# One attention step reordered: score tiles together, value product and denominators side by side, denominators inverted through 32x32 turns

## The chip, the cores and the metric

One core of one Trainium2 chip. The metric is the device time of one execution of the whole kernel, in microseconds; lower is better.

## The reference, cut to what matters

A gated cross-attention layer and a feed-forward layer on 4 batches of 1024 tokens, width 512, in fp32. The change lies in the attention (16 heads of 32):

```python
qh, kh, vh = proj(q, w_q, b_q), proj(k, w_k, b_k), proj(v, w_v, b_v)
scores = jnp.einsum('bhsd,bhtd->bhst', qh, kh) / np.sqrt(D_K)
attn = jax.nn.softmax(scores, axis=-1)
out = jnp.einsum('bhst,bhtd->bhsd', attn, vh)
```

## The kernel before, in words

Four passes follow one another, each a block of its own in which every engine runs its own program and waits on semaphores that are written by hand: `project_pass`, `attend_pass`, `merge_pass`, `feed_pass`. Only `attend_pass` is changed.

It works in *halves*: four heads (one group `g`) and 512 query tokens of one batch. There are 8 halves a batch and 32 in all. A half has 8 *steps*, one for each 128 keys, so there are 256 steps. What a step `s` does on TensorE (PE):

- `scores` (L672) twice, p = 0 and 1: two matmuls each, keys stationary, into the PSUM pairs `st_ps[0]` and `st_ps[1]`. ScalarE (ACT) takes the exponential of each pair into `probs` (L556).
- `scores_for_max` (L655) four times: score tiles of a half that comes 8 tiles and more later, of which only each row's maximum is wanted. They go to two PSUM banks in turn, `sm_ps[0]` and `sm_ps[1]`. VectorE (DVE) reduces each tile (L590) and then adds to `sm_read`; a tile's load on PE waits for the `sm_read` of the tile two before it, which had the same bank. Below the four tiles of a step are M0 to M3; M0 and M2 go to `sm_ps[0]`, M1 and M3 to `sm_ps[1]`.
- `weigh_v` (L686): the product of the probabilities of the step before with the values, four heads at a time, each on 32 columns of the array, into `o_ps`.
- `weigh_ones` (L709): the same form with a matrix of ones, on pairs of `probs` that GpSimd (POOL) has added (L522), which sums the denominators into `den_ps`.

Every 8th step is a *turn* (`s % 8 == 6`): the maxima of the next half are complete, DVE makes `mneg` of them (L594), PE turns it (`turn_maxima`, L660, into `sm_ps[1]`), DVE splits it in two (L600, L602), and SP sends it to the rows of `qs` that the next half's scores need. M1 waits for that split.

After a half ACT copies the numerators (L562) and the denominators (L566, `read_denominator`) out of PSUM, DVE inverts the 512 columns of denominators in eight pieces of 64, one a step (L611), and POOL multiplies (L527) and SP stores. PE's first `weigh_ones` of the next half waits for `den_read`.

Of the kernel before, what the change touches and what calls it, by code (L numbers as in the profile page):

```python
# [29 lines left out]
P = 128  # L30
# [3 lines left out]
DH = D // HEADS  # L34
# [5 lines left out]
NT = 512  # L40
# [317 lines left out]
def attend_pass(nc, q_hi, q_lo, k_hi, k_lo, v_in, oT):  # L358
# [15 lines left out]
    KT = SEQ // P  # L374
    QT = NT // P
    HALVES = SB * GROUPS
    BSTEPS = KT * HALVES
    PAIRS = BSTEPS // 2
# [5 lines left out]
    ONES_LAG = 4  # L384
    N2 = NT // 2
    QK_LOADS = 3 * (SB + 1)
    with ExitStack() as ctx:
        m = Mem(nc, ctx, "att")
# [10 lines left out]
        m_lo = m.sb("m_lo", [GH * QT, P], F32R)  # L399
        o_raw = [m.sb(f"o_raw{i}", [P, NT]) for i in range(2)]  # L400
        den = [m.sb(f"den{i}", [P, NT]) for i in range(2)]
        o_fin = [m.sb(f"o_fin{i}", [P, NT]) for i in range(2)]
        st_ps = [ctx.enter_context(nc.psum_tensor(f"att_st{i}", [P, 2, NT], F32)) for i in range(2)]
        sm_ps = [m.ps(f"sm{i}") for i in range(2)]
        o_ps = m.ps("o")
        den_ps = m.ps("den")
# [15 lines left out]
        ones_done = m.sem("ones_done")  # L422
        o_read = m.sem("o_read")
        den_read = m.sem("den_read")
        inv_done = m.sem("inv_done")
        o_done = m.sem("o_done")
        o_stored = [m.sem(f"o_stored{i}") for i in range(2)]
        block = ctx.enter_context(nc.Block())
# [11 lines left out]
        def exists(b, n, per_batch):  # L440

            return not isinstance(b, int) or per_batch * b + n < per_batch * BATCH
# [61 lines left out]
        @block.gpsimd  # L504
        def _(pool):
            nc.gpsimd.memset(ident[:], 0.0).then_inc(consts, 1)
            pool.wait_ge(consts, 1)
            nc.gpsimd.affine_select(out=ident[:], in_=ident[:], compare_op=ALU.not_equal, fill=1.0,
                                    base=0, pattern=[[-1, P]], channel_multiplier=1).then_inc(consts, 1)
            nc.gpsimd.memset(ones[:], 1.0).then_inc(consts, 1)  # L510
            for g in range(GROUPS):
                pool.wait_ge(consts, 3 + g)
                nc.gpsimd.memset(ks[g][STACK:MROWS].bitcast(F32), 1.0).then_inc(consts, 1)
            pool.sem_inc(o_done, 2)
            pool.sem_inc(sum_done, 2)

            def add_pair(b, q):

                pool.wait_ge(ones_done, PAIRS * b + q + 1)
                pool.wait_ge(exp_done, 2 * BSTEPS * b + 4 * q + 6)  # L520
                slot = 2 * q % PS
                nc.gpsimd.tensor_tensor(psum[q % 2][:], probs[:, slot], probs[:, slot + 1], ALU.add).then_inc(sum_done, 1)  # L522

            def normalise(b, h):
                pool.wait_ge(o_stored[h % 2], DMA * (GROUPS * b + h // 2 + 1))
                pool.wait_ge(inv_done, HALVES * b + h + 1)
                nc.gpsimd.tensor_tensor(o_fin[h % 2][:], o_raw[h % 2][:], den[h % 2][:], ALU.mult).then_inc(o_done, 1)  # L527

            BEFORE = 10
            def batch(b):  # L530
                for q in range(BEFORE, PAIRS + BEFORE):
                    if q % 4 == BEFORE % 4:
                        normalise(b, (q - BEFORE) // 4)
                    if added(b, q):
                        add_pair(b, q)

            for q in range(BEFORE):
                add_pair(0, q)
            with pool.Fori(0, BATCH - 1) as b:
                batch(b)  # L540
            batch(BATCH - 1)

        @block.scalar
        def _(act):
            act.sem_inc(exp_done, 2)
            act.sem_inc(o_read, 1)
            act.sem_inc(den_read, 1)

            def exps(b, s):
                for p in range(2):  # L550
                    act.wait_ge(st_done, 2 * BSTEPS * b + 2 * s + p + 1)
                    if p == 0:

                        act.wait_ge(pv_done, BSTEPS * b + s + 1)
                        act.wait_ge(sum_done, PAIRS * b + s // 2 + 1)
                    nc.scalar.activation(probs[:, s % PS, 2 * p:2 * p + 2], st_ps[p][:], ACT.Exp,  # L556
                                         scale=SCALE).then_inc(exp_done, 1)

            def read_numerator(b, h):
                act.wait_ge(pv_done, BSTEPS * b + KT * (h + 1) + PS)  # L560
                act.wait_ge(o_done, HALVES * b + h + 1)
                nc.scalar.copy(o_raw[h % 2][:], o_ps[:]).then_inc(o_read, 1)  # L562

            def read_denominator(b, h):
                act.wait_ge(ones_done, PAIRS * b + KT // 2 * (h + 1) + 2)
                nc.scalar.copy(den[h % 2][:], den_ps[:]).then_inc(den_read, 1)  # L566

            def step(b, s):
                if exists(b, s, BSTEPS):
                    exps(b, s)  # L570
                if s >= KT and s % KT == 0:
                    read_numerator(b, s // KT - 1)
                if s >= KT and s % KT == ONES_LAG - 1:
                    read_denominator(b, s // KT - 1)

            for s in range(4):
                step(0, s)
            with act.Fori(0, BATCH - 1) as b:
                for s in range(4, BSTEPS + 4):
                    step(b, s)  # L580
            for s in range(4, BSTEPS + 4):
                step(BATCH - 1, s)

        @block.vector
        def _(dve):
# [16 lines left out]
                nc.vector.tensor_tensor(m_lo[:], sm_ps[1][0:GH * QT, 0:P], m_hi[:].bitcast(F32),  # L602
                                        ALU.subtract).then_inc(m_lo_done, 1)

            E8 = NT // KT

            def invert(b, h, e):

                if e == 0:
                    dve.wait_ge(den_read, HALVES * b + h + 2)  # L610
                ins = nc.vector.reciprocal(den[h % 2][:, e * E8:(e + 1) * E8], den[h % 2][:, e * E8:(e + 1) * E8])  # L611
                if e == KT - 1:
                    ins.then_inc(inv_done, 1)

            BEFORE = KT + ONES_LAG
            def step(b, s):
                turn = s % KT == KT - 2 and exists(b, s // KT + 1, HALVES)
                for k in range(PER):
                    if k == 1 and turn:
                        parts(b, s // KT + 1)  # L620
                    if k == turn and s >= BEFORE:
                        invert(b, (s - BEFORE) // KT, (s - BEFORE) % KT)
                    n = TILES + AHEAD + PER * s + k
                    if exists(b, n, BTILES):
                        maxima(b, n)
# [15 lines left out]
        def _(pe):  # L641
            def scores_for_max(b, n):

                h, i = divmod(n, TILES)
                g, half = place(h)
                j, r = divmod(i, QT * SB)
                st, th = divmod(r, SB)
                if i == 0 and half == 0:
                    pe.wait_ge(qk_in[g], QK_LOADS * DMA * (b + 1 + h // HALVES))
                if i == 1 and not (isinstance(b, int) and HALVES * b + h == 0):  # L650
                    pe.wait_ge(m_lo_done, HALVES * b + h)
                dst, banks = bank(b, n)
                if not (isinstance(b, int) and BTILES * b + n < banks):
                    pe.wait_ge(sm_read, BTILES * b + n + 1 - banks)
                nc.tensor.matmul(dst, qs[g][0:STACK, half, j, st * P:(st + 1) * P],  # L655
                                 ks[g][0:STACK, j, th * NT:(th + 1) * NT], start=True, stop=True).then_inc(sm_done, 1)
# [57 lines left out]
            def step(b, s):  # L714
                tiles = [n for n in range(TILES + AHEAD + PER * s, TILES + AHEAD + PER * (s + 1))
                         if exists(b, n, BTILES)]
                turn = s % KT == KT - 2 and exists(b, s // KT + 1, HALVES)
                if exists(b, s, BSTEPS):
                    scores(b, s, 0)
                    for n in tiles[0:1]:  # L720
                        scores_for_max(b, n)
                    scores(b, s, 1)
                    if turn:
                        turn_maxima(b, s // KT + 1)
                    else:
                        for n in tiles[1:2]:
                            scores_for_max(b, n)
                if s >= 1 and exists(b, s - 1, BSTEPS):
                    weigh_v(b, s - 1)
                for n in tiles[1:3] if turn else tiles[2:3]:  # L730
                    scores_for_max(b, n)
                if s >= ONES_LAG:
                    weigh_ones(b, (s - ONES_LAG) // 2, s % 2)
                for n in tiles[3:4]:
                    scores_for_max(b, n)

            pe.sem_inc(pv_done, PS)
            pe.sem_inc(ones_done, 2)
            pe.wait_ge(consts, 3)
# [780 lines left out]
```

## Time and profile before

| what | us |
|---|---|
| median of 3 runs | 2161.12 |
| lowest and highest | 2159.75, 2163.46 |
| span of the profiled execution | 2159.4 |
| busy: PE, DVE, POOL, ACT | 2008.0, 1667.4, 970.9, 883.6 |

The profiled execution's own time is its span, from the first to the last instruction, and what lies around it; the median of the runs stands 1.7 us above the span. PE is busy for 93% of the span. The attention is the stretch from about 330 us to about 1370 us.

### The profile page before, as it was taken

What the parts mean: (1) busy time and instruction counts of PE and PEld (TensorE: products, weight loads), DVE (VectorE), ACT (ScalarE), POOL (GpSimd) and SP (SyncE); (2) the same over time, 40 slices, a digit from 0 to 9 for tenths busy, and PEclk for the clock granted to TensorE, in tenths of its full rate; (3) what the DMA queues carried; (4) which work ended last, traced back from release to release, by engine and by line L of the source; (5) the groups of instructions that cost most, each with busy time, mean ns of one, the idle gap of its engine ahead of it and who ended that gap; (6) DMA issues with size and microseconds to landing.
All of it is one profiled execution on the core that took longest, in us unless ns stands there. A gap on an engine that the chain in (4) does not pass through costs nothing. (4 is left out here: it accounts for less than half of the span.)

```text
span 2159.4 us, 31947 instructions
## 1 busy us (share of the span) xinstructions
PE 2008.0 (93%) x10594; PEld 1258.7 (58%) x10594; DVE 1667.4 (77%) x2723; ACT 883.6 (41%) x1142; POOL 970.9 (45%) x406
## 2 busy tenths in 40 slices
PE   7999954999999999999999999687799999999997
PEld 6888842444444444444444444466678778778776
DVE  6455534777777777777777776488799999999998
ACT  3222210555545555455555556355333233223322
POOL 0000020566656666556666667588233333333332
PEclk9999975999999999999999999899799999999999
DMA  6656478003333223333322300598201101101100
GB/s 246 245 185 223 156 190 180 2 6 80 80 80 75 50 50 66 79 80 74 79 51 51 68 8 11 170 341 297 74 1 59 59 0 58 59 0 58 59 29 32
DMA packets 117728, 200.27 MB, mean 93 GB/s; under 512 B 7632, under 2 KB 41424, under 8 KB 117584
## 3 DMA queue, kind: packets, MB, share of 16 engines
q1 hardware_dynamic: 117584, 198.48, 31.8%
q8 instruction: 74, 1.21, 0.2%
q14 instruction: 70, 0.57, 0.1%
HBM read 122.43 MB, written 75.50 MB: 92 GB/s over the span
## 5 line engine op out<-in xcount | busy, mean ns | idle before, releaser
L590 DVE TENSOR_REDUCE att_mx<-att_sm 128x1 f32<-128x512 f32 x1004 | 657.0, 675 | 254.6 <-PE att_sm L655 254.5
L522 POOL TENSOR_TENSOR att_psum<-att_probs 128x2048 f32<-128x2048 f32 x127 | 582.2, 4584 | 426.8 <-PE att_den L709 357.8
L556 ACT ACTIVATE att_probs<-att_st 128x1024 f32<-128x1024 f32 x512 | 496.9, 1021 | 502.5 <-PE att_st L672 439.8
L655 PE MATMUL att_sm<-att_ks,att_qs 96*128 96x512 f32 x1004 | 452.4, 458 | 27.3 <-DMA att_ks<-k_lo 22.0
L655 PEld LDWEIGHTS att_sm<-att_ks,att_qs 96*128 96x128 f32 x1004 | 188.3, 190 | 368.5 <-DVE att_mx L590 224.6
L1268 POOL TENSOR_TENSOR ffn_a<-ffn_a,ffn_v 128x512 f32<-128x512 f32 x128 | 214.4, 1675 | 411.8 <-DVE ffn_v L1289 411.8
L672 PE MATMUL att_st<-att_qs,att_ks 98*128 98x512 f32 x1024 | 325.1, 400 | 31.7 <-issue 31.7
L686 PE MATMUL att_o<-att_probs,att_vg 128*32 128x512 f32 x2048 | 276.2, 612 | 0.1
L1222 ACT ACTIVATE ffn_g<-ffn_v,ffn_lower_bias 128x512 f32<-128x512 f32 x128 | 92.8, 725 | 428.8 <-DVE ffn_v L1289 428.8
L672 PEld LDWEIGHTS att_st<-att_qs,att_ks 98*128 98x128 f32 x1024 | 195.5, 192 | 70.3 <-issue 36.0
L1442 PE MATMUL ffn_acc<-wf_hi,ffn_y 128*128 128x512 f32 x512 | 206.9, 404 | 13.8 <-DVE ffn_x_raw L1330 9.7
L1426 PE MATMUL ffn_h<-ffn_x_hi,wf_hi 128*128 128x512 f32 x512 | 203.8, 398 | 4.4 <-DVE ffn_x_lo L1347 4.4
L1442 PE MATMUL ffn_acc<-wf_lo,ffn_y 128*128 128x512 f32 x512 | 204.4, 399 | 0.0
L1426 PE MATMUL ffn_h<-ffn_x_hi,wf_lo 128*128 128x512 f32 x512 | 203.0, 397 | 0.0
L1426 PE MATMUL ffn_h<-ffn_x_lo,wf_hi 128*128 128x512 f32 x512 | 202.8, 396 | 0.0
L1318 DVE TENSOR_SCALAR ffn_y<-ffn_g 128x512 fp32r<-128x512 f32 x128 | 179.0, 1398 | 4.4
L709 PE MATMUL att_den<-att_psum,att_ones 128*32 128x256 f32 x2032 | 162.3, 391 | 0.0
L611 DVE RECIPROCAL att_den<-att_den 128x64 f32<-128x64 f32 x256 | 136.3, 538 | 27.2 <-ACT att_den L566 22.3
L1442 PEld LDWEIGHTS ffn_acc<-wf_hi,ffn_y 128*128 128x128 f32 x512 | 97.0, 190 | 45.4 <-DVE ffn_x_raw L1330 13.7
L1426 PEld LDWEIGHTS ffn_h<-ffn_x_hi,wf_hi 128*128 128x128 f32 x512 | 97.5, 191 | 27.2 <-DVE ffn_x_lo L1347 4.5
L197 POOL TENSOR_TENSOR prj_rstd<-prj_mv,prj_eps_half 128x4 f32<-128x4 f32 x8 | 1.6, 201 | 244.6 <-DVE prj_mv L269 244.6
L1426 PEld LDWEIGHTS ffn_h<-ffn_x_hi,wf_lo 128*128 128x128 f32 x512 | 97.4, 190 | 22.7
(133 smaller groups left out, 2587.2 us busy)
## 6 DMA issues: line engine op xcount, KB each, us to landing
att_qs<-q_hi SPq DMA_DIRECT2D x64, 256.0 KB, 10.7
att_ks<-k_hi SPq DMA_DIRECT2D x32, 512.0 KB, 9.9
prj_ct<-in_ctxT SPq DMA_DIRECT2D x8, 1024.0 KB, 9.3
prj_xt<-in_x SPq DMA_DIRECT2D x8, 1024.0 KB, 11.1
k_hi<-prj_kh SPq DMA_DIRECT2D x8, 1024.0 KB, 4.3
k_lo<-prj_kl SPq DMA_DIRECT2D x8, 1024.0 KB, 6.5
v<-prj_vt SPq DMA_DIRECT2D x8, 1024.0 KB, 4.3
att_qs<-q_lo SPq DMA_DIRECT2D x32, 256.0 KB, 7.8
```

What stands on the lines that cost most here:

```text
L522: nc.gpsimd.tensor_tensor(psum[q % 2][:], probs[:, slot], probs[:, slot + 1], ALU.add).then_inc(sum_done, 1)
L556: nc.scalar.activation(probs[:, s % PS, 2 * p:2 * p + 2], st_ps[p][:], ACT.Exp, scale=SCALE).then_inc(exp_done, 1)
L590: nc.vector.tensor_reduce(mx2[h % 2][:, i // SB, i % SB:i % SB + 1], bank(b, n)[0], AX_X, ALU.max).then_inc(sm_read, 1)
L611: ins = nc.vector.reciprocal(den[h % 2][:, e * E8:(e + 1) * E8], den[h % 2][:, e * E8:(e + 1) * E8])
L655: nc.tensor.matmul(dst, qs[g][0:STACK, half, j, st * P:(st + 1) * P], ks[g][0:STACK, j, th * NT:(th + 1) * NT], start=True, stop=True).the ...
L672: mm = nc.tensor.matmul(st_ps[p][:, j % 2], ks[g][0:MROWS, j, kt * P:(kt + 1) * P], qs[g][0:MROWS, half, j], start=True, stop=True)
L686: mm = nc.tensor.matmul(o_ps[j * DH:(j + 1) * DH], vg[g][:, kt, j * DH:(j + 1) * DH], probs[:, s % PS, j], start=(kt == 0), stop=(kt == KT ...
L709: mm = nc.tensor.matmul(den_ps[j * DH:(j + 1) * DH, cols], ones[:], psum[q % 2][:, j, cols], start=first and part == 0, stop=last and part ...
L1268: nc.gpsimd.tensor_tensor(a[:, b], a[:, b], v[:, b], ALU.subtract).then_inc(f_done, 1)
L1318: nc.vector.tensor_scalar(y[:, s % 4], g1[:, b], MAGIC, MAGIC, ALU.add, ALU.subtract).then_inc(y_lo_done, 1)
L1426: mm = nc.tensor.matmul(h_ps[s % HB][:], lhsT, rhs, start=(j == 0), stop=(j == len(products) - 1))
L1442: mm = nc.tensor.matmul(acc[t][:], lhsT, rhs, start=(f == 0 and j == 0), stop=(f == KF - 1 and j == len(products) - 1))
```

## The change

On PE the order within a step is another. On DVE the denominators are taken straight from PSUM: a transpose of 32x32 blocks into `den` (`spread`), the reciprocal of one column of each block, 16 in all (`invert`), and a transpose back from a broadcast of those 16 (`gather`). The three stand at the start of the DVE steps that are 4, 5 and 6 modulo 8. ACT no longer copies the denominators.

```diff
+        inv = m.sb("inv", [P, NT // DH, 1])
...
             def normalise(b, h):
                 pool.wait_ge(o_stored[h % 2], DMA * (GROUPS * b + h // 2 + 1))
+                pool.wait_ge(o_read, HALVES * b + h + 2)
                 pool.wait_ge(inv_done, HALVES * b + h + 1)
...
-            def read_denominator(b, h):
-                act.wait_ge(ones_done, PAIRS * b + KT // 2 * (h + 1) + 2)
-                nc.scalar.copy(den[h % 2][:], den_ps[:]).then_inc(den_read, 1)
...
-                if e == 0:
-                    dve.wait_ge(den_read, HALVES * b + h + 2)
-                ins = nc.vector.reciprocal(den[h % 2][:, e * E8:(e + 1) * E8], den[h % 2][:, e * E8:(e + 1) * E8])
-                if e == KT - 1:
-                    ins.then_inc(inv_done, 1)
+            def spread(b, h):
+                dve.wait_ge(ones_done, PAIRS * b + KT // 2 * (h + 1) + 2)
+                dve.wait_ge(o_done, HALVES * b + h + 1)
+                nc.vector.transpose(den[h % 2][:], den_ps[:]).then_inc(den_read, 1)
+
+            def invert(b, h):
+                dve.wait_ge(den_read, HALVES * b + h + 2)
+                dve.wait_ge(inv_done, HALVES * b + h)
+                nc.vector.reciprocal(inv[:], den[h % 2][:].rearrange("p (c w) -> p c w", w=DH)[:, :, 0:1]).then_inc(inv_short, 1)
+
+            def gather(b, h):
+                dve.wait_ge(inv_short, HALVES * b + h + 1)
+                nc.vector.transpose(den[h % 2][:].rearrange("p (c w) -> p c w", w=DH),
+                                    inv[:].broadcast_to([P, NT // DH, DH])).then_inc(inv_done, 1)
...
+                e = (s - BEFORE) % KT
                 for k in range(PER):
                     if k == 1 and turn:
                         parts(b, s // KT + 1)
-                    if k == turn and s >= BEFORE:
-                        invert(b, (s - BEFORE) // KT, (s - BEFORE) % KT)
+                    if k == 0 and s >= BEFORE and e < 3:
+                        (spread, invert, gather)[e](b, (s - BEFORE) // KT)
...
+                early, late = (tiles[0:1], tiles[1:]) if turn else (tiles, [])
+                for n in early[0:1]:
+                    scores_for_max(b, n)
                 if exists(b, s, BSTEPS):
                     scores(b, s, 0)
-                    for n in tiles[0:1]:
-                        scores_for_max(b, n)
-                    scores(b, s, 1)
                     if turn:
                         turn_maxima(b, s // KT + 1)
-                    else:
-                        for n in tiles[1:2]:
-                            scores_for_max(b, n)
+                for n in early[1:2]:
+                    scores_for_max(b, n)
+                if exists(b, s, BSTEPS):
+                    scores(b, s, 1)
+                for n in early[2:]:
+                    scores_for_max(b, n)
                 if s >= 1 and exists(b, s - 1, BSTEPS):
                     weigh_v(b, s - 1)
-                for n in tiles[1:3] if turn else tiles[2:3]:
-                    scores_for_max(b, n)
                 if s >= ONES_LAG:
                     weigh_ones(b, (s - ONES_LAG) // 2, s % 2)
-                for n in tiles[3:4]:
+                for n in late:
                     scores_for_max(b, n)
```

PE in one step that is no turn, before (`att_sm` is a score tile for the maxima and its number the bank, `att_st` the scores, `att_o` the value product, `att_den` the denominators; the register instructions between the rows are left out):

```order
L672 MATMUL att_st0<-att_qs1,att_ks1 128x512 x2
L655 MATMUL att_sm0<-att_ks1,att_qs1 128x512
L672 MATMUL att_st1<-att_qs1,att_ks1 128x512 x2
L655 MATMUL att_sm1<-att_ks1,att_qs1 128x512
L686 MATMUL att_o<-att_probs,att_vg1 32x512 x4
L655 MATMUL att_sm0<-att_ks1,att_qs1 128x512
L709 MATMUL att_den<-att_psum0,att_ones 32x256 x4
L655 MATMUL att_sm1<-att_ks1,att_qs1 128x512
```

The same step after the change:

```order
L657 MATMUL att_sm0<-att_ks1,att_qs1 128x512
L674 MATMUL att_st0<-att_qs1,att_ks1 128x512 x2
L657 MATMUL att_sm1<-att_ks1,att_qs1 128x512
L674 MATMUL att_st1<-att_qs1,att_ks1 128x512 x2
L657 MATMUL att_sm0<-att_ks1,att_qs1 128x512
L657 MATMUL att_sm1<-att_ks1,att_qs1 128x512
L688 MATMUL att_o<-att_probs,att_vg1 32x512 x4
L711 MATMUL att_den<-att_psum0,att_ones 32x256 x4
```

M2 and M3 stood between and behind the two narrow groups; now they are next to each other ahead of both, and the narrow groups are adjacent.

PE in a turn step and the first row of the step behind it, after the change:

```order
L657 MATMUL att_sm0<-att_ks2,att_qs2 128x512
L674 MATMUL att_st0<-att_qs1,att_ks1 128x512 x2
L662 MATMUL att_sm1<-att_ident,att_mneg 16x128
L674 MATMUL att_st1<-att_qs1,att_ks1 128x512 x2
L688 MATMUL att_o<-att_probs,att_vg1 32x512 x4
L711 MATMUL att_den<-att_psum1,att_ones 32x256 x4
L657 MATMUL att_sm1<-att_ks2,att_qs2 128x512
L657 MATMUL att_sm0<-att_ks2,att_qs2 128x512
L657 MATMUL att_sm1<-att_ks2,att_qs2 128x512
L657 MATMUL att_sm0<-att_ks2,att_qs2 128x512
```

Before, two of the three late tiles stood between `att_o` and `att_den` and one behind `att_den`, and the next step began with `att_st`; now four tiles of the maxima follow one another in the two banks.

## Rows read from the trace of the kernel before

**Rows 1.** The page's head: busy us (share of the span) and number of instructions

```profile
span 2159.4 us, 31947 instructions
PE 2008.0 (93%) x10594; PEld 1258.7 (58%) x10594; DVE 1667.4 (77%) x2723; ACT 883.6 (41%) x1142; POOL 970.9 (45%) x406
```

**Rows 2.** Busy time by stretch, steady attention; columns in the first line

```profile
core 0: us, PE busy (x) PEld busy (x) DVE busy (x) ACT busy (x) POOL busy (x), PEclk, DMA share, GB/s
385.00:1334.00 949.00, 939.47 (x5844) 424.10 (x5847) 741.93 (x1295) 504.08 (x545) 590.79 (x150) 0.99 0.25 56
```

**Rows 3.** Waits of PE's weight loads, 420 to 1400: us, times, longest

```profile
PEld att_sm L655 <- DVE att_mx L590: 207.5, 257, 2.9
```

**Rows 4.** Timeline of one step: start us, us, engine, line, out<-in, count [idle before]

```profile
702.79 4.59 POOL L522 TENSOR_TENSOR att_psum<-att_probs 128x2048 f32<-128x2048 f32 x1 [3.10 <-PE att_den L709]
702.87 0.63 PE L672 MATMUL att_st<-att_qs,att_ks 98*128 98x512 f32 x2
...
703.34 0.40 PE L655 MATMUL att_sm<-att_ks,att_qs 96*128 96x512 f32 x1
...
703.57 0.62 PE L672 MATMUL att_st<-att_qs,att_ks 98*128 98x512 f32 x2
703.68 0.55 DVE L611 RECIPROCAL att_den<-att_den 128x64 f32<-128x64 f32 x1
...
704.03 0.40 PE L655 MATMUL att_sm<-att_ks,att_qs 96*128 96x512 f32 x1
704.13 1.22 DVE L590 TENSOR_REDUCE att_mx<-att_sm 128x1 f32<-128x512 f32 x2
...
704.36 1.06 PE L686 MATMUL att_o<-att_probs,att_vg 128*32 128x512 f32 x8
...
705.36 0.50 PE L655 MATMUL att_sm<-att_ks,att_qs 96*128 96x512 f32 x1
...
705.79 0.64 PE L709 MATMUL att_den<-att_psum,att_ones 128*32 128x256 f32 x8
705.89 0.69 DVE L590 TENSOR_REDUCE att_mx<-att_sm 128x1 f32<-128x512 f32 x1 [0.54 <-PE att_sm L655]
...
706.36 0.50 PE L655 MATMUL att_sm<-att_ks,att_qs 96*128 96x512 f32 x1
...
706.70 0.63 PE L672 MATMUL att_st<-att_qs,att_ks 98*128 98x512 f32 x2
```

**Rows 5.** Timeline, an early step without denominators; PE, its loads and DVE

```profile
382.56 0.72 PE L655 MATMUL att_sm<-att_ks,att_qs 96*128 96x512 f32 x2
...
383.09 0.69 DVE L590 TENSOR_REDUCE att_mx<-att_sm 128x1 f32<-128x512 f32 x1 [0.73 <-PE att_sm L655]
...
383.84 0.19 PEld L655 LDWEIGHTS att_sm<-att_ks,att_qs 96*128 96x128 f32 x1 [0.52 <-DVE att_mx L590]
...
384.43 0.19 PEld L655 LDWEIGHTS att_sm<-att_ks,att_qs 96*128 96x128 f32 x1
```

**Rows 6.** Timeline, last steps, with no tiles for the maxima left

```profile
1338.66 1.06 PE L686 MATMUL att_o<-att_probs,att_vg 128*32 128x512 f32 x8
...
1339.54 0.61 PE L709 MATMUL att_den<-att_psum,att_ones 128*32 128x256 f32 x8
...
1340.09 1.20 PE L672 MATMUL att_st<-att_qs,att_ks 98*128 98x512 f32 x4
```

**Rows 7.** Timeline of one turn step and the start of the next

```profile
833.69 0.64 PE L672 MATMUL att_st<-att_qs,att_ks 98*128 98x512 f32 x2
...
834.86 0.28 PE L660 MATMUL att_sm<-att_ident,att_mneg 128*16 128x128 f32 x1
835.07 1.06 PE L686 MATMUL att_o<-att_probs,att_vg 128*32 128x512 f32 x8
...
837.68 0.63 PE L672 MATMUL att_st<-att_qs,att_ks 98*128 98x512 f32 x2
```

**Rows 8.** Timeline, the end of the attention

```profile
1364.43 0.59 ACT L566 COPY att_den<-att_den 128x512 f32<-128x512 f32 x1 [1.99 <-PE att_den L699]
1365.05 3.43 DVE L611 RECIPROCAL att_den<-att_den 128x64 f32<-128x64 f32 x8 [10.56 <-ACT att_den L566]
1368.63 1.26 POOL L527 TENSOR_TENSOR att_o_fin<-att_o_raw,att_den 128x512 f32<-128x512 f32 x1 [6.41 <-DVE att_den L611]
```

**Rows 9.** Timeline, POOL and ACT around the step behind that of rows 4

```profile
707.33 1.29 POOL L527 TENSOR_TENSOR att_o_fin<-att_o_raw,att_den 128x512 f32<-128x512 f32 x1
...
710.45 4.58 POOL L522 TENSOR_TENSOR att_psum<-att_probs 128x2048 f32<-128x2048 f32 x1 [1.83 <-PE att_den L709]
```

More of the change, by code:

```diff
@@ L425, in attend_pass @@
         inv_done = m.sem("inv_done")
+        inv_short = m.sem("inv_short")
         o_done = m.sem("o_done")
@@ L546, in _ @@
             act.sem_inc(o_read, 1)
-            act.sem_inc(den_read, 1)
             def exps(b, s):
@@ L572, in step @@
                     read_numerator(b, s // KT - 1)
-                if s >= KT and s % KT == ONES_LAG - 1:
-                    read_denominator(b, s // KT - 1)
             for s in range(4):
@@ L603, in parts @@
                                         ALU.subtract).then_inc(m_lo_done, 1)
-            E8 = NT // KT
-            def invert(b, h, e):
-                if e == 0:
-                    dve.wait_ge(den_read, HALVES * b + h + 2)
-                ins = nc.vector.reciprocal(den[h % 2][:, e * E8:(e + 1) * E8], den[h % 2][:, e * E8:(e + 1) * E8])
-                if e == KT - 1:
-                    ins.then_inc(inv_done, 1)
+            def spread(b, h):
[10 more added lines that the diff above has]
+                                    inv[:].broadcast_to([P, NT // DH, DH])).then_inc(inv_done, 1)
             BEFORE = KT + ONES_LAG
@@ L717, in step @@
                 turn = s % KT == KT - 2 and exists(b, s // KT + 1, HALVES)
+                early, late = (tiles[0:1], tiles[1:]) if turn else (tiles, [])
+                for n in early[0:1]:
+                    scores_for_max(b, n)
                 if exists(b, s, BSTEPS):
                     scores(b, s, 0)
-                    for n in tiles[0:1]:
-                        scores_for_max(b, n)
-                    scores(b, s, 1)
                     if turn:
                         turn_maxima(b, s // KT + 1)
-                    else:
-                        for n in tiles[1:2]:
-                            scores_for_max(b, n)
+                for n in early[1:2]:
[4 more added lines that the diff above has]
+                    scores_for_max(b, n)
                 if s >= 1 and exists(b, s - 1, BSTEPS):
                     weigh_v(b, s - 1)
-                for n in tiles[1:3] if turn else tiles[2:3]:
-                    scores_for_max(b, n)
                 if s >= ONES_LAG:
                     weigh_ones(b, (s - ONES_LAG) // 2, s % 2)
-                for n in tiles[3:4]:
+                for n in late:
                     scores_for_max(b, n)
+            pe.sem_inc(den_read, 1)
             pe.sem_inc(pv_done, PS)
```

## The prediction

> **What bounds the kernel now.** The page's head gives PE 93% of the span and DVE 77% [rows 1]. Only the attention changes, so the stretches come next: in steady attention PE is busy for 939 of 949 us at a clock of 0.99, DVE for 742, POOL for 591, ACT for 504 [rows 2]. PE sets the pace, DVE is the next. Busy matmul time says nothing of how dense the array's work is, so the step is read in the timeline, from one start to the next. One step takes 706.70 - 702.87 = 3.83 us [rows 4], a turn step 837.68 - 833.69 = 3.99 [rows 7]; a half is 7 x 3.83 + 3.99 = 30.8 us.
>
> The pieces of the step [rows 4], start to start: a pair of scores 0.47 (702.87 to 703.34), a full-width tile before another full-width one 0.23, a pair 0.46, a full tile before a narrow group 0.33 (704.03 to 704.36), the value group before a full tile 1.00, that tile before the next narrow group 0.43, the denominator group before a full tile 0.57, that tile before the scores 0.34. They add up to 3.83. So a full tile costs 0.23 among its like, and 0.10 more if a narrow group follows, 0.11 more if it stands behind one (its record is 0.50 long instead of 0.40: its weights were not loaded ahead). The waits name DVE for 207.5 us before the tiles' loads, 257 times, some 0.8 a time [rows 3]. Most of that is not DVE: in rows 4 the tile at 705.36 comes 1.00 behind the value group, the group's own time, and DVE had read its bank (703.34's tile, reduced from 704.13 on) before that. There is little waiting for DVE in today's step.
>
> **What the change does on PE if nothing waits.** The only place where the two narrow groups already stand next to each other is the tail: value group to denominators 0.88, denominators to full tile 0.55 [rows 6]. The new step, in its new order: M0 behind the narrow group 0.34, pair 0.47, M1 0.23, pair 0.46, M2 0.23, M3 before a narrow group 0.33, value group 0.88, denominators 0.55. Sum 3.49, against 3.83: 0.34 less a step. I take these as safe, since each has a row.
>
> **What it costs in waits.** M3 now follows M2 directly, and its bank is M1's. The time until a bank is free again is in rows 5, where two tiles stand adjacent today: loaded at 382.56, reduced from 383.09 for 0.69, so until 383.78, and the tile two places on is loaded at 383.84. That is 0.05 from the end of a reduce to the load, and 1.28 from load to load. The tile after that one comes at 384.43, 0.59 on, the pace of reduces that queue.
>
> In the new step, counted from M0's load: M1's matmul starts at 0.34 + 0.47 = 0.81 and ends at 1.21; the reduce begins 0.04 later (705.86 to 705.89 in rows 4) and ends at 1.94; M3 is loaded at 1.99. Unhindered, its matmul would start at 0.81 + 0.23 + 0.46 + 0.23 = 1.73. A tile whose load is not ahead reaches the next narrow group in 0.43, so the value group starts at 2.42, the denominators at 3.30, the next M0 at **3.85**. All but 0.02 of the 0.34 comes back as a wait, and the step is 3.85 against 3.83. (M2 needs M0's bank: M0 ends at 0.50, is reduced by 1.23, free at 1.28, ahead of 1.51. It does not wait.) What is late next is only what stands behind M3 on PE: both narrow groups. ACT's exponentials hang on the scores, which stand before M3.
>
> **The turn.** From M0's load: scores at 0.34, the turned maxima at 0.81, then 0.11 (the 0.21 of 834.86 to 835.07 [rows 7] less the 0.10 of a narrow follower), pair and change of width 0.23 + 0.33: the value group at 1.48, denominators 2.36, M1's load at 2.91. M2 fits behind it, M3 needs M1's bank, 1.28 later: 4.19. The next step's M0 needs M2's, 0.60 on: **4.79**. Against 3.99 that is +0.80. Before, a change of group or scores lay between these tiles, and DVE read them meanwhile. DVE's split of the maxima is ready by about 1.8, so M1 does not wait for it; `mneg` follows the reduce of the previous M3 (load 1.99 + 0.54 + 0.69 = 3.22, then 0.2), before 3.85 + 0.81.
>
> **The inversion.** Removed from DVE: eight reciprocals of 0.55 a half [rows 4]. They stood beside PE's work; DVE was not the last to be waited for, so this gives nothing in the steady part. Added: the transpose out of PSUM, a reciprocal of 16 columns (a quarter of 0.55 and a fixed part, some 0.2), and the transpose back. No transpose of this kind is in the trace. Below, a transpose that hides altogether costs nothing; above, one at the reciprocal's pace takes 8 x 0.55 = 4.4. The nearest row is DVE's own single pass over 128x512 of PSUM, 0.69 [rows 4], and I take that. The first one waits for the denominators' end, at about 0.11 of its step, and stands ahead of M0's reduce: it ends at 0.80, M0's reduce starts at 0.72 instead of 0.54, M1's at 1.32 instead of 1.25, and that step is 0.07 longer. The other two lie in the gap between the previous M3's reduce (3.22) and this M0's (3.85 + 0.54 = 4.39), 1.17 wide: hidden. At 4.4 each, the first would add 3.9 and the last 3.2, so 7.1 x 31 = 220 us; this end is far from the nearest row. ACT's copy of the denominators, 0.59, goes; ACT was never waited for. `inv_done` comes five steps earlier, but POOL multiplies at the same place in its queue.
>
> **The end.** Behind the last denominators stand a copy of 0.59 and 3.43 of reciprocals before POOL's multiply [rows 8], about 4.2 with the gaps, on the way to the next pass. New: 0.69 + 0.2 + 0.69 with gaps, 1.8. That is -2.4.
>
> **The sum.** A half: six plain steps x 0.02, one with the transpose 0.09, the turn 0.80: +1.01. The maxima run out before the last half, so x 31: +31.3. Less 2.4: **+29**. The profiled span is 2159.4, the median of the runs 1.7 above it [rows 1], so I add to the median: 2161.1 + 29 = **2190 us**.
>
> **A rule on the shared port.** During POOL's add, 702.79 to 707.38, a reciprocal with one SBUF input ran at 703.68 in its usual 0.55 [rows 4]. The Trainium skill (SBUF — State Buffer, "SBUF: two separate sides") says that a VectorE operation in a two-port mode and a GpSimd operation hold the shared ports exclusively, and the other blocks for the whole instruction. The reciprocal bears no sign of it, and no run here shows it for a transpose.
>
> **The rivals.**
> - *The forecast*, own range 2178 to 2204 (0.06 either way on a plain step is 13 us over the 211 plain steps: 984 tiles in fours are 246 steps, less 31 turns and the 4 first ones without denominators): **0.70**.
> - *The transposes are slow*: at 1.3 each, twice the row, the first adds 0.6 and the last 0.13, x 31 = 23 us more: about 2213. For it: no row. Against it: DVE's passes over 512 columns take 0.69. **0.10**.
> - *The last transpose is held by POOL's add.* It reads SBUF. If it came behind the add's start it would wait up to 4.6, and with 0.7 of cover left 3.9 x 31 = 121 us: about 2311. Against it: it starts at about 3.45, some 0.6 before the add, which stands behind the denominator group (POOL is done at 708.62, starts again at 710.45 [rows 9]). **0.04**. The Trainium skill's exclusive port of that page is this mechanism.
> - *Faster.* M3 does not wait, because M1's reduce frees the bank in time. A plain step is then 3.49, a half 7 x -0.34 + 0.80 = -1.6, x 31 = -49, and the end -2: about 2110. It decides from the point where M3's wait costs less than 0.36 - 0.12 = 0.24 a step. For it: only that the wait is a difference of two chains. Against it: the 1.28 from load to load [rows 5] is as measured. **0.09**.
> - *No change*: the reduce is a little quicker and the turn overlaps better, within 4 us of today: **0.07**.
>
> **Numbers.** Within 0.2% (about what a measurement of this kernel can tell) is 2156.8 to 2165.4. Chances: faster 0.09, same 0.07, slower 0.84. The range of 8 in 10 leaves out the faster case and the port's, and the slow transposes in part: 2162 to 2215. The likeliest is 2190.
>
> **What would show it.** Steps: plain ones 3.85 apart from value group to value group; M3's load 0.05 behind the end of M1's reduce in every plain step; value group to denominators 0.88; turn steps 4.79, with a wait of 0.6 before M3 and 0.25 before the next M0; DVE busy lower by 31 x (4.4 - 1.6) = 87 us; the transpose out of PSUM near 0.69; the last multiply about 4.4 - 2.4 = 2 us behind the end of the last denominators. I am wrong if plain steps are clearly under 3.8, if the transposes are over 1 us, or if something other than the banks (code loading, the clock) takes a new share.

## The result and the profile after

| | before | after |
|---|---|---|
| median, us (4 runs each) | 2161.27 | 2178.60 |
| lowest and highest | 2159.75, 2163.46 | 2175.44, 2179.70 |
| span of the profiled execution | 2159.4 | 2176.8 |

The ratio is 1.0083 (95%: 1.0068 to 1.0097): the change costs 17.3 us. The page's head after the change, to be set against [rows 1]:

```profile
span 2176.8 us, 31867 instructions
PE 1994.9 (92%) x10594; PEld 1279.1 (59%) x10594; DVE 1621.8 (75%) x2563; ACT 865.8 (40%) x1110; POOL 969.5 (45%) x406
```

All engines are busy for less time (only PE's loads are not), PE's matmuls for 13 us less, and yet the kernel is longer. Here is the same steady stretch as in [rows 2]:

```profile
385.00:1334.00 949.00, 904.32 (x5695) 433.99 (x5699) 685.61 (x1123) 475.46 (x502) 574.69 (x146) 1.00 0.25 56
```

PE's busy time in it fell from 939 to 904 of 949 us, and so did its matmuls, from 5844 to 5695: fewer tiles go through in the same time, with more idle time between them. A plain step in the timeline, against [rows 4] (start us, us, engine, line, out<-in, count, idle before):

```profile
705.44 0.50 PE L657 MATMUL att_sm<-att_ks,att_qs 96*128 96x512 f32 x1
...
705.98 2.69 DVE L586 TENSOR_REDUCE att_mx<-att_sm 128x1 f32<-128x512 f32 x4 [1.15 <-PE att_sm L657]
...
706.25 0.40 PE L657 MATMUL att_sm<-att_ks,att_qs 96*128 96x512 f32 x1
...
706.94 0.98 PE L657 MATMUL att_sm<-att_ks,att_qs 96*128 96x512 f32 x2
...
707.42 0.19 PEld L657 LDWEIGHTS att_sm<-att_ks,att_qs 96*128 96x128 f32 x1 [0.51 <-DVE att_mx L586]
...
707.85 1.06 PE L688 MATMUL att_o<-att_probs,att_vg 128*32 128x512 f32 x8
...
708.74 0.61 PE L711 MATMUL att_den<-att_psum,att_ones 128*32 128x256 f32 x8
...
709.28 0.50 PE L657 MATMUL att_sm<-att_ks,att_qs 96*128 96x512 f32 x1
```

From M0 to M0 it takes 709.28 - 705.44 = 3.84 us. The two narrow groups are 0.89 apart, and the next full tile comes 0.54 later, as in the tail of before [rows 6]. M3 is the second tile of the row at 706.94; its load stands at 707.42, 1.98 behind M0, and waited for DVE's reduce of M1. A turn step, against [rows 7]; 719.98 is the row of M1 and M2, 721.25 the load of M3, 721.85 that of the next M0:

```profile
717.07 0.50 PE L657 MATMUL att_sm<-att_ks,att_qs 96*128 96x512 f32 x1
...
717.87 0.28 PE L662 MATMUL att_sm<-att_ident,att_mneg 128*16 128x128 f32 x1
...
718.55 1.06 PE L688 MATMUL att_o<-att_probs,att_vg 128*32 128x512 f32 x8
...
719.43 0.61 PE L711 MATMUL att_den<-att_psum,att_ones 128*32 128x256 f32 x8
...
719.98 0.73 PE L657 MATMUL att_sm<-att_ks,att_qs 96*128 96x512 f32 x2
720.51 2.57 DVE L586 TENSOR_REDUCE att_mx<-att_sm 128x1 f32<-128x512 f32 x4 [1.72 <-PE att_sm L657]
721.25 0.19 PEld L657 LDWEIGHTS att_sm<-att_ks,att_qs 96*128 96x128 f32 x1 [0.98 <-DVE att_mx L586]
...
721.85 0.19 PEld L657 LDWEIGHTS att_sm<-att_ks,att_qs 96*128 96x128 f32 x1 [0.41 <-DVE att_mx L586]
```

721.85 - 717.07 = 4.78. DVE stood idle for 1.72 us ahead of 720.51, then had four tiles in a row to reduce, and PE's loads of M3 and of the next M0 waited for it.

DVE's groups, 700 to 1300 us (busy us, mean ns; idle before them):

```profile
L586 DVE TENSOR_REDUCE att_mx<-att_sm 128x1 f32<-128x512 f32 x599 | 395.7, 687 | 148.2 <-PE att_sm L657 146.0
L604 DVE STREAM_TRANSPOSE att_den<-att_den 128x512 f32<-128x512 f32 x19 | 13.6, 716 | 16.2 <-PE att_den L711 13.6 <-issue 2.6
L613 DVE STREAM_TRANSPOSE att_den<-att_inv 128x512 f32<-128x512 f32 x19 | 13.3, 701 | 0.0
L609 DVE RECIPROCAL att_inv<-att_den 128x16 f32<-128x16 f32 x19 | 4.6, 244 | 0.0
```

The transposes run at 0.72 and 0.70 us, the short reciprocal at 0.24. The end of the attention, against [rows 8]: the first start to the multiply was 4.20 (1364.43 to 1368.63) and is now 1.92.

```profile
1387.49 0.72 DVE L604 STREAM_TRANSPOSE att_den<-att_den 128x512 f32<-128x512 f32 x1 [12.24 <-PE att_den L701]
...
1389.41 1.26 POOL L530 TENSOR_TENSOR att_o_fin<-att_o_raw,att_den 128x512 f32<-128x512 f32 x1 [4.15 <-DVE att_den L613]
```

### The profile page after: what moved, and what is told of

Its sections match the earlier page's. It is cut to its first block and busy times, and to the rows that moved or that the text cites. A ratio compares the mean times of both kernels' runs of the same rounds, so it can differ in the third digit from the quotient of the medians.

```text
span 2176.8 us, 31867 instructions
## 1 busy us (share of the span) xinstructions
PE 1994.9 (92%) x10594; PEld 1279.1 (59%) x10594; DVE 1621.8 (75%) x2563; ACT 865.8 (40%) x1110; POOL 969.5 (45%) x406
## 5 line engine op out<-in xcount | busy, mean ns | idle before, releaser
L711 PE MATMUL att_den<-att_psum,att_ones 128*32 128x256 f32 x2032 | 156.7, 381 | 0.0
L711 PEld LDWEIGHTS att_den<-att_psum,att_ones 128*32 128x32 f32 x2032 | 66.0, 110 | 151.6 <-issue 151.1
L1430 PEld LDWEIGHTS ffn_h<-ffn_x_lo,wf_hi 128*128 128x128 f32 x512 | 97.3, 190 | 22.5
```

Of the source, the lines that this page charges most:

```text
L711: mm = nc.tensor.matmul(den_ps[j * DH:(j + 1) * DH, cols], ones[:], psum[q % 2][:, j, cols], start=first and part == 0, stop=last and part ...
L1430: mm = nc.tensor.matmul(h_ps[s % HB][:], lhsT, rhs, start=(j == 0), stop=(j == len(products) - 1))
```

## The experiments

Below, a *half* is 8 steps measured from value group to value group, in steady state; the *turn pair* is the turn step and the one behind it, measured the same way, with the turn's own interval first. All of these are in us. In the kernel before a plain step takes 3.83, the turn pair 3.71 + 4.12 and a half 30.81. After the change a plain step takes 3.84, the step with the first transpose 3.94, the turn pair 2.90 + 5.73 and a half 31.79. (The value group stands earlier in the new turn step; only the sum of the pair compares.) A ratio is to the kernel before, on the same chip.

### The two parts of the change apart

The new order alone. The diff is that of `step` on PE in the section on the change, applied to the kernel before; ACT's copy and DVE's eight reciprocals stay.

> The kernel before with the new order on PE alone; the inversion stays as it was (a copy on ACT, eight reciprocals on DVE). Theory (a tile waits until DVE has read its bank): plain steps 3.84 and turn steps as in the changed kernel, and one step in eight is worse, since the first reciprocal waits for ACT's copy and stands ahead of M0's reduce: that step about 4.4 instead of 3.94. Sum about 15 us over the changed kernel, 2190 to 2200. Rival (the transposes on VectorE cost the time, the order gains): under 2161, near 2100.

Measured: 2204.27 us, ratio 1.0197 (1.0183 to 1.0211), a half of 32.50; the time is above the range given. Plain steps take 3.84. The step with the first reciprocal takes 4.36, close to the 4.4 expected. That reciprocal waits for ACT's copy and comes out right in front of the reduces; M0 was loaded at 417.51. All reduces of the step come late by it: M2's load waits too, 1.90 behind M0, and M3's stands 2.49 behind M0 instead of 1.98. ACT, DVE and the loads in that step:

```profile
417.64 0.59 ACT L566 COPY att_den<-att_den 128x512 f32<-128x512 f32 x1 [1.03 <-PE att_den L709]
...
418.26 0.55 DVE L611 RECIPROCAL att_den<-att_den 128x64 f32<-128x64 f32 x1 [1.36 <-ACT att_den L566]
...
418.73 2.51 DVE L590 TENSOR_REDUCE att_mx<-att_sm 128x1 f32<-128x512 f32 x4
...
419.41 0.19 PEld L655 LDWEIGHTS att_sm<-att_ks,att_qs 96*128 96x128 f32 x1 [0.68 <-DVE att_mx L590]
...
420.00 0.19 PEld L655 LDWEIGHTS att_sm<-att_ks,att_qs 96*128 96x128 f32 x1 [0.41 <-DVE att_mx L590]
```

What was not expected is the turn pair, 2.90 + 6.02, which is 0.29 longer than with the new inversion. DVE and M3's load in the step behind a turn, whose M0 was loaded at 430.49:

```profile
429.14 1.98 DVE L590 TENSOR_REDUCE att_mx<-att_sm 128x1 f32<-128x512 f32 x3 [1.25 <-PE att_sm L655]
...
431.04 0.54 DVE L611 RECIPROCAL att_den<-att_den 128x64 f32<-128x64 f32 x1
...
432.77 0.19 PEld L655 LDWEIGHTS att_sm<-att_ks,att_qs 96*128 96x128 f32 x1 [0.41 <-DVE att_mx L590]
```

DVE is behind after the turn's three tiles, and one more reciprocal now stands between them and M0's reduce. M3 is loaded 2.28 behind M0; in the kernel after, which has no reciprocal there, it is 2.00 (721.85 to 723.85).

The new inversion alone: the kernel after with `step` on PE as before.

> The changed kernel with PE's old order; the new inversion stays. Theory: plain steps 3.83, turns as before, 2.3 us less at the end: about 2158 to 2160. Rival (the transposes cost the time): over 2170.

Measured: 2171.53, ratio 1.0046 (1.0032 to 1.0060), a half of 31.36. Plain steps take 3.83, but the turn pair takes 3.71 + 4.67, 0.55 longer than before. That was not expected, and the time is where the rival had put it. In the turn step:

```profile
425.37 4.57 POOL L524 TENSOR_TENSOR att_psum<-att_probs 128x2048 f32<-128x2048 f32 x1 [3.06 <-PE att_den L711]
...
426.45 0.19 DVE L590 TENSOR_REDUCE att_mneg<-att_mx 128x16 f32<-128x32 f32 x1
426.55 0.70 DVE L613 STREAM_TRANSPOSE att_den<-att_inv 128x512 f32<-128x512 f32 x1
...
427.18 0.65 DVE L586 TENSOR_REDUCE att_mx<-att_sm 128x1 f32<-128x512 f32 x1
427.75 0.26 DVE L596 CAST att_m_hi<-att_sm 16x128 fp32r<-16x128 f32 x1
428.05 0.28 DVE L598 TENSOR_TENSOR att_m_lo<-att_sm,att_m_hi 16x128 fp32r<-16x128 f32 x1
...
428.46 0.72 PE L657 MATMUL att_sm<-att_ks,att_qs 96*128 96x512 f32 x2 [0.49 <-DVE att_m_lo L598]
```

The transpose back stands ahead of M0's reduce, behind which DVE splits the maxima, and M1 waits for the split. To test that, the same kernel with the transpose back one step later:

```diff
-                    if k == 0 and s >= BEFORE and e < 3:
-                        (spread, invert, gather)[e](b, (s - BEFORE) // KT)
+                    if k == 0 and s >= BEFORE and e in (0, 1, 3):
+                        {0: spread, 1: invert, 3: gather}[e](b, (s - BEFORE) // KT)
```

> As e2_inversion_only (PE's old order, new inversion), with the transpose back one step later, out of the turn step. Theory: in e2_inversion_only it stands between the maxima's end and the first reduce of the turn step and so delays the split on which M1 waits; moved, the turn returns from 4.66 to 4.1 and the whole to 2.3 us under the kernel before, 2159. Rival (the inversion costs PE time by itself): stays at 2171.

Measured: 2157.07, ratio 0.9985 (0.9976 to 0.9994); the turn pair is back at 3.71 + 4.11, the half at 30.80. So the 0.55 was the transpose's place and not the transpose itself, and in the old order the inversion, well placed, changes nothing in a half.

The halves give a table of two by two: old order 30.81 with the old inversion and 31.36 with the new one, new order 32.50 and 31.79. The new order costs 1.69 with the old inversion and 0.43 with the new one: the two parts are not additive. The 0.43 is small because the old order pays 0.55 for the transpose's place; against the well-placed inversion (30.80) the new order costs 0.99. The old inversion costs 0.71 in the new order and nothing in the old one, since in the new order DVE is late where the reduces come.

### Is it the bank that M3 waits for?

Both kernels with a reduce of 128 of a tile's 512 columns. This leaves out the maximum over the other columns; everything else is the same.

```diff
-... bank(b, n)[0],
+... bank(b, n)[0][:, 0:P],
```

> The changed kernel with each maximum taken over 128 of the tile's 512 columns (the rest of the maximum is left out; the matmuls stay whole), so DVE frees a bank some 0.4 sooner. Theory: M3 no longer waits, plain steps 3.49, turn steps about 4.1, 2085 in all. Rival (the narrow groups give nothing by standing together): plain steps stay at 3.8.

> The kernel before with the same shortened maximum (128 of 512 columns; the rest of the maximum is left out). Theory: it did not wait for DVE, so plain steps stay at 3.83 and the whole within 3 us of 2160. Rival (the waits that name DVE for 207 us are real): it falls by much of that, under 2000 to 2100.

Measured: after, 2082.23, ratio 0.9635 (0.9621 to 0.9650), a half of 28.44 with plain steps of 3.49 and a turn pair of 2.90 + 4.60. Before, 2156.70, ratio 0.9980 (0.9970 to 0.9990), a half still 30.82. The new order with the short reduce:

```profile
702.59 0.50 PE L657 MATMUL att_sm<-att_ks,att_qs 96*128 96x512 f32 x1
...
703.83 0.29 DVE L586 TENSOR_REDUCE att_mx<-att_sm 128x1 f32<-128x128 f32 x1 [0.41 <-PE att_sm L657]
...
704.66 1.06 PE L688 MATMUL att_o<-att_probs,att_vg 128*32 128x512 f32 x8
...
705.54 0.61 PE L711 MATMUL att_den<-att_psum,att_ones 128*32 128x256 f32 x8
...
706.08 0.50 PE L657 MATMUL att_sm<-att_ks,att_qs 96*128 96x512 f32 x1
```

706.08 - 702.59 = 3.49, the sum that the prediction made for PE without a wait. The reduce takes 0.29 instead of 0.69. The halves of the order before do not feel it; what that run gains lies outside its steady halves. The order after gives back all of its stall in the plain steps. The Trainium skill (TensorEngine Tiling (Array Packing), "Key Properties") says that a change of tiling mode drains TensorE. These rows agree in so far as a plain step with one change into the narrow form instead of two is 0.34 shorter once nothing waits; what part of that is a drain and what part the loads that do not run ahead, they do not show.

The waits of PE's loads in the order before, 400 to 1350 us, with the short reduce:

```profile
PEld att_sm L655 <- DVE att_mx L590: 273.8, 444, 2.3
```

Here DVE is long done, and the row is no smaller than that of before (211.7 us in the same window, 207.5 in [rows 3]). So in the order before that time was for the most part not a wait for DVE.

### Where the stall can be moved

First M1 directly behind M0. Its reduce then follows M0's at once and should be over 0.1 earlier:

```diff
-"M0 s0 M1 s1 M2 M3 V D"
+"M0 M1 s0 s1 M2 M3 V D"
```

(Here and below: M a tile for the maxima, s a pair of scores, T the turned maxima, V the value product, D the denominators; the first line is the order of the kernel after, a turn step being "M0 s0 T s1 V D M1 M2 M3".)

> The changed kernel with M1 directly behind M0 in plain steps (M0 M1 scores scores M2 M3 value denominators). Theory: M1's reduce now queues behind M0's and ends at 1.83 instead of 1.94 after M0's load, so M3 is free 0.1 sooner: plain steps 3.74 to 3.75; the step with the transpose out of PSUM stays near 3.95. Sum about 12 us under the changed kernel, 2166. Rival (the distance of M2 and M3 from the scores or the denominators sets the step): plain steps stay 3.84.

Measured: 2180.93, ratio 1.0101 (1.0085 to 1.0118): no gain, where 2166 was expected. The plain steps are 3.74, as expected, and a half is 31.35 where nothing else happens. But in 8 of the 29 steady halves the steps behind the turn take 1.6 us more. The trace shows one such place below, in the turn and behind it, and then two stretches with PE's clock (us, PE, PEld, DVE, ACT, POOL, granted clock, DMA share, GB/s):

```profile
460.39 1.09 PE L657 MATMUL att_sm<-att_ks,att_qs 96*128 96x512 f32 x2 [0.55 <-DVE att_mx L586]
...
461.67 0.50 PE L657 MATMUL att_sm<-att_ks,att_qs 96*128 96x512 f32 x1 [0.19 <-DVE att_mx L586]
...
463.91 1.94 PE L688 MATMUL att_o<-att_probs,att_vg 128*32 128x512 f32 x8
```

```profile
440.00:460.00 20.00, 19.74 (x136) 9.22 (x128) 13.91 (x25) 10.30 (x11) 13.94 (x4) 1.00 0.04 15
463.00:467.00 4.00, 4.00 (x21) 1.29 (x20) 1.29 (x2) 1.75 (x2) 0.21 (x1) 0.58 0.00 0
```

The value group takes 1.94 instead of 1.06, at a granted clock of 0.58 over the stretch: most of it at 1.2 of the two levels of 1.2 and 2.4 GHz. Ahead of the fall PE had the turn's waits for DVE, 0.55 and 0.19. The kernel after has a wait of that kind in its turn too (0.55 at 721.25), and its clock is 1.00 over the steady stretch. The eight places are not scattered: they lie three halves apart wherever no loop jump is between them. Why the clock falls there and not in the kernel after is not settled by these runs.

The same with the transpose out of PSUM behind two reduces instead of ahead of all (`if k == (2 if e == 0 else 0)`):

> As e5_m1_early, and the transpose out of PSUM stands behind the first two reduces of its step instead of ahead of them. Theory: its 0.72 no longer delays a bank that PE waits for; that step falls to 3.75 too, another 7 us less: 2159. Rival (a transpose out of PSUM disturbs PE wherever it stands): no change against e5_m1_early.

Measured: 2170.62, ratio 1.0045 (1.0028 to 1.0062). The step with the transpose is as long as the others now, 3.74, as expected, and the half is 31.15. But 6 of 29 halves still have the 1.6 us, and the time is above the 2159 expected.

Then the turn: its tiles spread out again, since three full tiles in a row behind it were what DVE could not follow.

```diff
-turn "M0 s0 T s1 V D M1 M2 M3"
+turn "M0 s0 T V M1 M2 D M3 s1", next step "M0 s0 M1 s1 M2 V M3 D"
```

> As e6_m1_early_spread_third, and in the turn step and the one behind it the tiles for the maxima are spread between the other groups again (turn: M0 scores T value M1 M2 denominators M3 scores; next: M0 scores M1 scores M2 value M3 denominators). Theory: the turn and the two steps beside it, 12.5 us together in the changed kernel, come to 11.6 and a half to 30.25 against 30.81 before: 2131 to 2145, faster than both kernels. Rival (each change of width costs more than the bank waits that it avoids): no faster than e6_m1_early_spread_third.

Measured: 2143.91, ratio 0.9929 (0.9914 to 0.9943). The half is 30.69 and not the 30.25 expected (turn 2.44 + 5.26, next 4.30), and no half among the 29 has the extra 1.6. With the step behind the turn as "M0 s0 M1 M2 s1 M3 V D":

> As e7_mixed, but in the step behind the turn M2 stands before the second scores, which there waited 0.16 for ACT in e7_mixed, and the value group and the denominators are adjacent again (M0 scores M1 M2 scores M3 value denominators). Theory: the wait for ACT is filled with a tile and one change of width goes: a half 30.2 to 30.5 instead of 30.69, 2130 to 2140. Rival (e7_mixed is already bound by the banks in that step): 2144 as e7_mixed.

Measured: 2134.32, ratio 0.9884 (0.9866 to 0.9902), a half of 30.27: 26 us faster than the kernel before and 44 faster than the change. PE and DVE in its turn, timeline:

```profile
701.00 1.07 PE L688 MATMUL att_o<-att_probs,att_vg 128*32 128x512 f32 x8
...
701.99 0.73 PE L657 MATMUL att_sm<-att_ks,att_qs 96*128 96x512 f32 x2
...
702.53 1.98 DVE L586 TENSOR_REDUCE att_mx<-att_sm 128x1 f32<-128x512 f32 x3 [0.81 <-PE att_sm L657]
...
702.66 0.64 PE L711 MATMUL att_den<-att_psum,att_ones 128*32 128x256 f32 x8
...
703.27 0.50 PE L657 MATMUL att_sm<-att_ks,att_qs 96*128 96x512 f32 x1
...
703.62 0.63 PE L674 MATMUL att_st<-att_qs,att_ks 98*128 98x512 f32 x2
```

The denominators and a pair of scores stand where DVE reads the tiles, and PE has no gap. Only the turn of the kernel after changed, to "M0 s0 T s1 V M1 M2 D M3":

> The changed kernel with only the turn step altered: M1 and M2 stand between the value group and the denominators, as in the kernel before. Theory: M1 to the next M0 is then no run of four tiles; the turn pair falls from 8.63 to about 8.2, the whole by some 13 us to 2165 to 2168. Rival (plain steps, not the turns, carry the loss): no change from 2179.

Measured: 2170.15, ratio 1.0044 (1.0029 to 1.0059), a half of 31.33; the turn pair fell from 8.63 to 2.90 + 5.29 = 8.19. The turn alone gives back about half of the loss, less than the reordering of all three kinds of step. The pair is as expected; the time is above the 2165 to 2168 expected, and the waits at the loop jumps (below) are 16.5 us instead of 10.4.

### Both kernels again

> The changed kernel once more, for a second trace. Open: in its first trace the waits for code at the loop's jumps add up to 10.2 us (15.8 in the kernel before) and the passes behind the attention are 3.4 us shorter, though the change touches neither. If these are properties of the program, both come back within 1 us; if they are chance of the execution, they move by several us. Steps stay 3.84 and turn pairs 8.63.

> The kernel before once more, for a second trace: the waits for code at the jumps within 1 us of 15.8 and the passes behind the attention within 1 us of 787.0 if they belong to the program, else several us away. Steps stay 3.83 and turn pairs 7.82.

Measured: 2177.50 and 2161.02, one execution each, spans 2175.5 and 2159.2. The steps and the passes behind the attention came back within 1 us of the first traces, and so did the jumps of the kernel after (11.0); those of the kernel before came to 17.2 against 15.8, which is more than the 1 us expected. The account below uses both.

## Why the prediction was right or wrong

Slower was right, and the time lay in the range; the forecast of +29 us was too large by 12, and the forecast's own narrower range, 2178 to 2204, holds 2178.60 only at its lower edge. Here is the account of the +17.4 us between the two profiled spans, each line from the value groups' starts in the timelines (0.97 is the mean over the 25 steady halves without a jump):

| where | forecast | measured |
|---|---|---|
| steady halves | 31 x 1.01 = +31.3 | 29 x 0.97 = +28.1 |
| the start, first and last whole half | nothing of its own | +0.7 + 0.6 - 0.9 |
| lost at the two loop jumps | 0 | 10.4 against 15.8 = -5.4 |
| end of the attention | -2.4 | -2.3 |
| the passes behind | 0 | 783.6 against 787.0 = -3.4 |
| sum | +29 | +17.4 |

- **PE without waits, 3.49 a step**: right; the short reduce shows 3.49.
- **M3's wait eats the gain, 3.85**: right, 3.84 measured, M3's load 1.98 behind M0's against 1.99. The two runs with the short reduce show the wait for the bank as the cause: with the bank free earlier the new order runs at 3.49, and the old one stays where it was.
- **The turn, 4.79**: right, M1's load 2.91, M3's 4.18 and the next M0's 4.78 behind M0. The change of the turn alone confirms it.
- **The step with the transpose, +0.09**: measured +0.11. The transposes at 0.69: 0.72 and 0.70.
- **"The other two lie in the gap ... hidden"** is right in the new order only. In the old one the transpose back costs 0.55 a half, and the run with it moved shows where.
- **The reciprocals' removal "gives nothing in the steady part"**: true against the old order (half 30.80 against 30.81), but in the new order the old inversion would have cost another 32.50 - 31.79 = 0.71 a half. The argument "DVE is not the last to be waited for" was read from the order that the change takes away.
- **DVE busy lower by 87**: it fell by 45.6. The removed group is busy for 136, as forecast. The added ones are 32 x (0.72 + 0.70 + 0.24) = 53, and the 1004 reduces are 12 ns longer each. Summed one by one, DVE's records fall by 73; the busy time counts overlapping records of neighbours once, and so it falls by less.
- **The waits row [rows 3]** read as not DVE: right, as the short reduce in the old order shows.
- **The step that failed is the multiplication and what was put at nothing.** "So x 31" holds for 29 halves: the last whole one has few tiles left and is shorter after than before. With the start and the two end halves this is 2.8 of the 12 us. Nothing was entered for the loop jumps (5.4) and the passes behind (3.4). That the time lies 12 us under the forecast comes mostly from places that it did not look at, while a half was right to 0.04 us (1.01 against 0.97). At a jump PE stands idle for a while, and the trace names nothing that it waits for (`issue`). The row behind the first jump, before (first fence) and after (second):

```profile
636.53 1.22 PE L672 MATMUL att_st<-att_qs,att_ks 98*128 98x512 f32 x2 [3.05 <-issue]
```

```profile
642.92 0.49 PE L657 MATMUL att_sm<-att_ks,att_qs 96*128 96x512 f32 x1 [2.25 <-issue]
```

The excess over a steady half, summed over the four halves at the two jumps, is 15.8 and 17.2 in two executions of before, 10.4 and 11.0 in two of after (an expectation above has 10.2 for the first of these and calls them waits for code, which no row shows). A large part of the difference is PE's clock. Over the two halves at each jump the granted clock is 0.95 and 0.95 before (0.93 and 0.95 in the second execution) and 0.98 at both jumps in both executions of after. Before, PE runs from 636.5 to 642.0 at 0.50, the lower level; after, the clock is 1.00 from 640 to 660. The missing 0.03 of 139 us is some 4 us of the 5.4, an estimate from clocks of two digits. Most other runs go with it: 0.95 and 0.93 with only the turn changed (16.5 us), 0.95 and 0.95 in the new order with short reduces (15.8), 0.93 and 0.93 in the old order with the inversion well placed (19.1). The new order alone, with 0.98 and 0.95, loses as little as the kernel after (10.4), so the clock is not all of it. What makes the clock fall behind one jump and not behind another is open.

The passes behind the attention, whose text did not change, took 787.0 and 786.3 us before and 783.6 and 782.8 after, counted from the first row of the merge (1372.41 and 1393.19 in the first traces) to the end of the span.

The difference lies in the feed-forward pass: 637.3 to 638.1 us in the four executions with the old inversion (before twice, order alone, short reduce in the old order) and 634.2 to 635.1 in the ten with the new one, whichever the order. It goes with the inversion, then; how it reaches a pass whose own text is the same is open, and no run here tests it. The old order with the inversion well placed has the halves of before, and its 0.15% comes from outside them: the end and this pass, some 5.7 us, less 2 to 3 us more at the jumps (19.1).

- **The rivals.** Slow transposes: no, 0.72. Held by POOL's add: no, but the kernel after hardly tests it, since the transpose back starts inside an add only once there. The run with the inversion alone does: 31 of its 32 transposes back start inside an add (426.55 in the add from 425.37) and take 0.70 like the others. Of the exclusive port that the Trainium skill (SBUF — State Buffer, "SBUF: two separate sides") describes, no run here shows a hold on the transpose back. Faster because M3 does not wait: no, it waited 0.51 at its load. No change: no, the interval of the ratio ends above 1.

## What to carry to other kernels

Placing like tiles together on TensorE removes changes of width, 0.34 us a step here, but the tiles between them were what gave the reader of PSUM its time: work the gap from load to load of one bank (reduce, its start and its release, 1.28 us here) against the new spacing before counting the gain. Spread the tiles so that something else of PE's stands between two uses of a bank, above all at irregular steps, which can cost more than the plain ones: here the turn brought 0.80 of the 0.98 us that a half lost. An engine with spare time in the old order may have none at the same places in the new one; recompute cover in the new order for each part of the change.

## What the runs showed of the hardware beyond that

- A DVE transpose of 32x32 blocks over 128x512 fp32 takes 0.72 us out of PSUM and 0.70 from a broadcast of 16 SBUF columns; a reciprocal of 64 columns takes 0.55 and of 16 columns 0.24. At the end of the attention, ACT's copy and eight reciprocals in a row took 4.20 from start to multiply [rows 8], the three operations in their place 1.92.
- PE's granted clock can fall to its lower level in a dense loop: in the two orders with M1 behind M0 and an unspread turn it did so in 8 and 6 of 29 halves, at 1.6 us each, and the mean from 420 to 1340 us was 0.98 in both against 1.00 in the kernel after. With the turn's tiles spread it did not.
- The waits that a trace puts down to an engine can be those of something else: 273.8 us named DVE in a kernel whose reduces took 0.29 us each, and the step was as long as with reduces of 0.69.
